# A cross-network tower: nine copies of each chunk's fields in DRAM, read back in runs of several fields

**Profile.** How to read it: one execution, slowest core, us unless ns; L and a number is a source line. 1 busy time by engine, 2 the same in 40 slices (tenths; PEclk the granted TensorE clock), 3 DMA queues, 4 the chain that set the end, 5 groups by cost and what they waited for, 6 DMA issues and landing times.

```text
span 2546.5 us, 31591 instructions
## 1 busy us (share of the span) xinstructions
PE 2432.9 (96%) x7748; PEld 1445.1 (57%) x7748; DVE 2124.7 (83%) x1994; ACT 1192.2 (47%) x1422; POOL 1932.9 (76%) x1208
## 2 busy tenths in 40 slices
PE   3899999999999999999999999999999999999998
PEld 1356555555555555555555556655566555566564
DVE  3689887898978988799887898888897888878993
ACT  1155454454444455445454554454544554444552
POOL 7588886887868878688877888878886887865652
PEclk9899999999999999999999999999999999999998
DMA  7889997988979989788887888969988789879980
GB/s 203 207 213 212 207 213 165 219 209 202 224 168 214 222 205 213 179 209 207 219 209 182 211 210 205 223 161 223 220 207 192 194 214 208 208 175 223 213 188 0
DMA packets 295893, 507.69 MB, mean 199 GB/s; under 512 B 39371, under 2 KB 57195, under 8 KB 295419
## 3 DMA queue, kind: packets, MB, share of 16 engines
q1 hardware_dynamic: 275659, 500.06, 82.0%
q0 software_dynamic: 20000, 5.16, 1.8%
q10 hardware_dynamic: 16, 0.01, 0.0%
HBM read 496.83 MB, written 8.27 MB: 198 GB/s over the span
## 4 chain that ended last, share of the span: by engine, by line
PE 40%; POOL 24%; issue 16%; DMA 7%; SPq 7%; DVE 4%; ACT 1%; POOLq 0%; DVEq 0%; ACTq 0%
PE acc L813 21%; POOL prod_lo L467 15%; POOL emb L450 9%; PE acc L837 6%; PE acc L823 5%; PE acc L821 5%; DVE prod L599 3%; DMA ids_sb<-ids 3%; DMA x_dram<-h 2%; DMA x_rep<-x_dram 2%; SPq L386 2%; SPq L383 1%; SPq L373 1%; SPq L369 1%; ACT prod_hi L697 1%
## 5 line engine op out<-in xcount | busy, mean ns | idle before, releaser
L467 POOL TENSOR_TENSOR prod_lo<-prod,prod_hi 128x1024 fp32r<-128x1024 f32 x562 | 1331.6, 2384 | 416.0 <-ACT prod_hi L697 409.6
L599 DVE TENSOR_TENSOR prod<-x,x_rep 128x1024 f32<-128x1024 f32 x1152 | 1336.8, 1216 | 171.6 <-PE acc L837 82.1
L813 PE MATMUL acc<-prod,w_whole 128*128 128x512 f32 x2944 | 1404.1, 597 | 1.4 <-DVE prod L599 0.9
L697 ACT CAST prod_hi<-prod 128x1024 fp32r<-128x1024 f32 x562 | 589.1, 1048 | 559.6 <-DVE prod L599 423.5
L813 PEld LDWEIGHTS acc<-prod,w_whole 128*128 128x128 f32 x2944 | 558.9, 191 | 426.3 <-issue 349.4
L837 PE MATMUL acc<-prod_lo,w_hi 128*128 128x512 f32 x1316 | 637.8, 554 | 40.5 <-POOL prod_lo L467 40.2
L450 POOL DMA_INDIRECT emb<-table,ids_sb x585 | 556.8, 952 | 137.9 <-issue 117.3
L821 PE MATMUL acc<-prod_hi,w_hi 128*128 128x512 f32 x1316 | 591.1, 449 | 30.0 <-ACT prod_hi L697 29.2
L823 PE MATMUL acc<-prod_hi,w_lo 128*128 128x512 f32 x1316 | 521.7, 396 | 0.0
L837 PEld LDWEIGHTS acc<-prod_lo,w_hi 128*128 128x128 f32 x1316 | 244.9, 189 | 298.5 <-issue 211.6
L821 PEld LDWEIGHTS acc<-prod_hi,w_hi 128*128 128x128 f32 x1316 | 248.0, 188 | 147.9 <-issue 58.2
(11 more groups left out here) (46 smaller groups left out, 647.3 us busy)
## 6 DMA issues: line engine op xcount, KB each, us to landing
x_rep<-x_dram SPq DMA_DIRECT2D x576, 512.0 KB, 12.1
shifts<-x_dram SPq DMA_DIRECT2D x384, 256.0 KB, 3.7
x_rep<-x_dram SPq DMA_DIRECT2D x64, 384.0 KB, 10.3
own_last_sb<-x_dram SPq DMA_DIRECT2D x64, 256.0 KB
shifts<-x_dram SPq DMA_DIRECT2D x256, 64.0 KB
own_sb<-x_dram SPq DMA_DIRECT2D x64, 256.0 KB, 4.0
emb<-table,ids_sb POOLq DMA_INDIRECT x585
x_rep<-x_dram SPq DMA_DIRECT2D x64, 128.0 KB, 11.4
```

Source lines behind the costliest of these rows:

```text
L467: nc.gpsimd.tensor_tensor(prod_lo[:, p:p + 2, :], prod[:, p:p + 2, :], prod_hi[:, hi:hi + 2, :].bitcast(f32), ALU.subtract).then_inc(pool_ ...
L599: nc.vector.tensor_tensor(to, x.unsqueeze(1).to_broadcast([128, n, COLS]), operand, ALU.mult).then_inc(prod_ready, 1)
L697: nc.scalar.copy(prod_hi[:, hi:hi + 2, :], src).then_inc(hi_ready, 1)
L813: last = nc.tensor.matmul(z, w_whole[:, k, :], prod[:, ring + i, :], start=first and i == 0, stop=final and i == len(g.tiles) - 1)
```

**Timings so far.**

| what | before |
|---|---|
| median of 3 runs | 2545.12 us (2542.76 to 2548.52) |
| profiled execution, its own time / span | 2548.28 / 2546.5 us |
| TensorE busy | 2432.9 us, 96% |
| VectorE busy | 2124.7 us, 83% |
| GpSimd busy | 1932.9 us, 76% |
| ScalarE busy | 1192.2 us, 47% |
| SyncE's DMA queue | 500.06 MB, 82.0% of 16 engines' span |
| HBM read / written | 496.83 / 8.27 MB |

**Computes.**

```python
e = jnp.stack([tbl_0[ids[:, 0]], ..., tbl_38[ids[:, 38]]], axis=1)    # 2048 x 39 x 16
x0 = xk = e
for W, b in ((w0, b0), (w1, b1), (w2, b2)):                            # W: 39 x (39, 64, 64) x 128
    z = relu(einsum('bhd,bkd,hks->bsd', x0, xk, W) + b[None, :, None])
    # layers 0 and 1: the first 64 of s go on as xk, the last 64 go out; layer 2: all go out
logit = concatenate(direct, axis=1).sum(-1)                            # 2048 x 256
h = concatenate([logit, dense_ctx], axis=1)
y = relu(relu(h @ W_top1 + b_top1) @ W_top2 + b_top2) @ W_top3
```

**Change tried.** The DRAM tensor holds a chunk's 39 fields nine times in a row, and nine fields more, where it held them once and a part of them again. Each store writes a source row to all nine places. For layers 1 and 2, partitions 4i to 4i + 3 of tile t read field 11i + t (modulo 39), so that a load of four tiles reads 8 KB in a run; the weights' rows are permuted in the host's layout to fit. The five shift tiles of layer 0 come with one transfer of 10 KB runs in place of five. The columns of a chunk are now ordered half, sample, dim within the half. For the first chunk, two copies are stored, then layer 0's loads are issued, then the other seven copies are stored, and the loads for layer 1 wait for all of them. The ids of a block are fetched at other steps, and the wait for the output's store moves.

```diff
-AGAIN = 24
-X0_ROWS = 1 + FIELDS + AGAIN
+STRIDE, STRIDES = 11, 32
+REPEATS, MORE = 9, 9
+X0_ROWS = REPEATS * FIELDS + MORE
...
-FIRST_TURNS, FIRST_TURNS_AT = {0: 1, 3: 2, 6: 3}, {0: 1, 5: 2, 9: 3}
+FIRST_TURNS, FIRST_TURNS_AT = {0: 1, 3: 2, 8: 3}, {0: 1, 5: 2, 13: 3}
...
+        def fields_from(chunk, field, outer, inner, n=1):
+            base = x0_dram[bass.ds(chunk, 1), field:1 + field, :]
+            return bass.AP(base.tensor, base.offset, [[outer[0] * COLS, outer[1]],
+                                                      [inner[0] * COLS, inner[1]], [1, n * COLS]])
...
+            for b in (1, 2):
+                sp.dma_start(ids_sb[:, b % 2, :], ids[b * ROWS:(b + 1) * ROWS, :]).then_inc(ids_loaded[b % 2], 16)
...
             def store_x0(b):
                 sp.wait_ge(turned_taken, TURNS * (b + 1))
                 sp.sem_inc(waited, 1)
-                base = x0_dram[bass.ds(b * PER_BLOCK, 1), 1:2, :]
-                for row, fields in ((0, FIELDS), (FIELDS, AGAIN)):
-                    to = bass.AP(base.tensor, base.offset + row * COLS,
-                                 [[COLS // 2, 2 * fields], [X0_ROWS * COLS, PER_BLOCK], [1, COLS // 2]])
-                    sp.dma_start(to, x0_sb[0:2 * fields].rearrange("p (c n) -> p c n", c=PER_BLOCK)
+                base = x0_dram[bass.ds(b * PER_BLOCK, 1), 0:1, :]
+                chunks = x0_sb.rearrange("p (c n) -> p c n", c=PER_BLOCK)
+                for c in range(PER_BLOCK):
+                    to = bass.AP(base.tensor, base.offset + c * X0_ROWS * COLS,
+                                 [[COLS // 2, 2 * FIELDS], [FIELDS * COLS, REPEATS], [1, COLS // 2]])
+                    sp.dma_start(to, chunks[:, c:c + 1, :].to_broadcast([2 * FIELDS, REPEATS, COLS // 2])
                                  ).then_inc(x0_stored, 16)
-            def store_first_x0(c):
+                to = bass.AP(base.tensor, base.offset + REPEATS * FIELDS * COLS,
+                             [[COLS // 2, 2 * MORE], [X0_ROWS * COLS, PER_BLOCK], [1, COLS // 2]])
+                sp.dma_start(to, chunks[0:2 * MORE]).then_inc(x0_stored, 16)
...
+            def store_first_x0(c, repeats=range(REPEATS)):
                 if c < PER_BLOCK - 1:
-                    sp.wait_ge(first_turned_taken, c + 1)
+                    sp.wait_ge(first_turned_taken, TURNS * (c + 1))
                     signal = first_stored[c]
                 else:
                     sp.wait_ge(turned_taken, TURNS)
                     signal = x0_stored
                 sp.sem_inc(waited, 1)
-                halves = first_x0_sb.rearrange("p c f g b -> p c (f g) b")
+                fours = first_x0_sb[c].rearrange("p (f n) -> p f n", f=4)
                 base = x0_dram[c:c + 1, 0:1, :]
-                for row, p, half, n in ((0, 0, 0, 8), (FIELDS + HALF_GATHERS, 0, 1, 4), (FIELDS + 1, DIM, 0, 1)):
-                    rows = HALF_GATHERS * DIM - p
-                    to = bass.AP(base.tensor, base.offset + row * COLS,
-                                 [[SAMPLES, rows], [HALF_GATHERS * COLS, n], [1, SAMPLES]])
-                    sp.dma_start(to, halves[p:, c, half:half + n, :]).then_inc(signal, 16)
+                start, n = base.offset + repeats.start * FIELDS * COLS, len(repeats)
+                for four in range(4):
+                    row, p = max(FIRST_GATHERS * four - 1, 0), 0 if four else 2
+                    to = bass.AP(base.tensor, start + row * COLS,
+                                 [[COLS // 2, 2 * FIRST_GATHERS - p], [FIELDS * COLS, n], [1, COLS // 2]])
+                    sp.dma_start(to, fours[p:, four:four + 1, :].to_broadcast([2 * FIRST_GATHERS - p, n, COLS // 2])
+                                 ).then_inc(signal, 16)
+                if repeats.stop == REPEATS:
+                    to = bass.AP(base.tensor, base.offset + REPEATS * FIELDS * COLS, [[COLS // 2, 2 * MORE], [1, COLS // 2]])
+                    sp.dma_start(to, fours[2:2 + 2 * MORE, 0, :]).then_inc(signal, 16)
...
+                    sp.wait_ge(first_stored[rel], 16 * (4 if rel == 0 else FIRST_STORES))
...
+                for r in range(4 if section is FIRST and rel == 0 else 3):
                     sp.dma_start(shifts[32 * r:32 * (r + 1), SHORT_0, :],
                                  fields_from(c, 48, (1, 4), (1, 8))).then_inc(last_loaded, 16)
                 sp.dma_start(own_sb[:], fields_from(c, 0, (1, 32), (0, 4))).then_inc(own_loaded, 16)
-                for t in range(SHIFTS_0):
-                    sp.dma_start(shifts[:, t, :], fields_from(c, 4 * t, (1, 32), (1, 4))
-                                 ).then_inc(shifts_loaded[t // 2], 16)
+                sp.dma_start(tiles_to(shifts, slice(0, 128), 0, SHIFTS_0),
+                             fields_from(c, 0, (1, 32), (SHIFTS_0, 4), SHIFTS_0)).then_inc(shifts_loaded, 16)
...
-                sp.dma_start(x0_rep[0:KEPT, at:at + 4, :],
-                             fields_from(c, 8 * k, (0, KEPT), (2, 4))).then_inc(loaded, 16)
                 n = 3 if k == 4 else 4
-                sp.dma_start(x0_rep[KEPT:128, at:at + n, :],
-                             fields_from(c, 8 * k + 1, (0, KEPT), (2, n))).then_inc(loaded, 16)
+                sp.dma_start(tiles_to(x0_rep, slice(0, 128), at, n),
+                             fields_from(c, 4 * k, (STRIDE, STRIDES), (0, 128 // STRIDES), n)).then_inc(loaded, 16)
                 if k == 4:
-                    sp.dma_start(x0_rep[KEPT:128, at + 3, :],
-                                 fields_from(c, FIELDS - 1, (0, KEPT), (0, 1))).then_inc(loaded, 16)
-            def used(section, j, rel, tiles):
-                groups = section.find(2, rel).groups
-                return Counts(section, j).groups + max(g.n for g in groups if set(g.tiles) & set(tiles)) + 1
+                    for half in range(2):
+                        sp.dma_start(x0_rep[KEPT * half:KEPT * (half + 1), at + 3, :],
+                                     fields_from(c, TILES - 1, (STRIDE, STRIDES // 2), (0, 128 // STRIDES))
+                                     ).then_inc(loaded, 16)
...
+            store_first_x0(0, range(2))
             load_layer0(FIRST, None, 0)
+            store_first_x0(0, range(2, REPEATS))
             sp.wait_ge(weights_ready, 1)
+            sp.sem_inc(waited, 1)
+            sp.wait_ge(first_stored[0], 16 * (4 + FIRST_STORES))
...
-                if section is LOOP and rel % PER_BLOCK == 2:
-                    r = rel // PER_BLOCK % 2
-                    load_ids(2 * j + 2 + r, r, gathered_in(r, j + 1))
+                if section is LOOP and rel == 4:
+                    load_ids(2 * j + 3, 1, gathered_in(1, j + 1))
+                if section is LOOP and rel == 8:
+                    load_ids(2 * j + 4, 0, gathered_in(0, j + 2))
...
-                    direct[:, rel % 2, :, :].rearrange("p w (d b) -> p w b d", d=DIM),
-                    AX.X, ALU.add).then_inc(reduced, 1)
+                    direct[:, rel % 2, :, :].rearrange("p w (h b q) -> p w b h q", h=2, q=DIM // 2),
+                    AX.XY, ALU.add).then_inc(reduced, 1)
...
             def take_first_turned(c):
-                source = first_turned[:, 0:8 * SAMPLES].rearrange("p (g f b) -> p f g b", g=2, f=4)
-                act.wait_ge(first_turned_ready if c < PER_BLOCK - 1 else turned_ready,
-                            c + 1 if c < PER_BLOCK - 1 else TURNS)
-                copy = nc.scalar.copy(first_x0_sb[:, c], source)
-                if c < PER_BLOCK - 1:
-                    copy.then_inc(first_turned_taken, 1)
-                else:
-                    copy.then_inc(turned_taken, TURNS)
+                for g in range(TURNS):
+                    if c < PER_BLOCK - 1:
+                        act.wait_ge(first_turned_ready, TURNS * c + g + 1)
+                    else:
+                        act.wait_ge(turned_ready, g + 1)
+                    to = first_x0_sb[c].rearrange("p (f b q) -> p q f b", f=4, b=SAMPLES)[:, 4 * g:4 * (g + 1)]
+                    nc.scalar.copy(to, first_turned[g].rearrange("p (q f b) -> p q f b", q=4, f=4)
+                                   ).then_inc(first_turned_taken if c < PER_BLOCK - 1 else turned_taken, 1)
...
+                if section is FIRST and p.n == 1:
+                    act.wait_ge(turned_taken, TURNS)
...
             def turn_first(c):
                 pe.wait_ge(first_gathered[c] if c < PER_BLOCK - 1 else gathered[0], FIRST_ROWS)
                 if c > 0:
-                    pe.wait_ge(first_turned_taken, c)
-                for g in range(2):
-                    at = c * FIRST_WIDTH + g * HALF_GATHERS * DIM
-                    last = nc.tensor.transpose(first_turned[:, g * ROWS:(g + 1) * ROWS],
-                                               emb[:, 0, at:at + HALF_GATHERS * DIM], eye_sb[:])
-                    if c == PER_BLOCK - 1:
-                        last.then_inc(turned_ready, 1)
-                if c < PER_BLOCK - 1:
-                    last.then_inc(first_turned_ready, 1)
```

(62 more changed lines are left out.)

**Predicted.** The prediction took transfers to bound the start and TensorE the kernel after it. It summed 2545 - 10 (start) - 18 (earlier ids) = 2517 us, with a range of 2492 to 2543 us.

**After the run.** Change in run time: -2.8%.

| what | before | after |
|---|---|---|
| median | 2544.51 us (2542.76 to 2548.52) | 2472.37 us (2469.24 to 2476.03) |
| ratio, 95% interval | | 0.972 (0.9703 to 0.9737) |
| span of the profiled execution | 2546.5 us | 2468.9 us |
| fields' queue: packets, MB, share of 16 engines | 275659, 500.06, 82.0% | 152830, 534.84, 60.1% |
| HBM written | 8.27 MB | 47.19 MB |

The kernel is 72 us faster, and the range began at 2492 us. These are the stretches of the kernel after, which answer to the earlier trace rows; columns are as there.

The account below looks back on a forecast made before the run.

Parts of the forecast that it names:

- longer runs would make the loads cheaper: Field loads: runs of 8 and 10 KB for 2 KB cut the loads' share by a fifth to a quarter.
- cheaper transfers would give nothing in the steady part: Steady part: TensorE bounds it, busy 587.92 of 600 us, so the loads' smaller share is off the path.
- capped the steady gain at about 46 us: From 160 to 2450 us: no transfer can give back more than about 2%, some 46 us over 2,290 us.
- 18 us from ids fetched earlier: Steady part: ids fetched up to two chunks earlier take away half of TensorE's waits for GpSimd's low parts, 18 us.
- 10 us for the start: Start: loads some 18 us less, seven more copies of three chunks return about 8, several issues go; 10 us less.
- The rival: Each block's 2.9 MB stores delay loads 2 to 3 us in 15 blocks, ids' gain lost: about 2,575 us; slower 0.11.

**Why the prediction was wrong: the loads were on the path all along, and what slowed them was half-filled transfers.**

**The main cause.** The kernel before loaded the field tiles of layers 1 and 2 (`x_rep`) in pairs of transfers, each into 64 of the 128 partitions. The change writes all 128 partitions in each four-tile load. That alone carries the gain: with the kernel before altered so that each of these loads writes two tiles in 128 partitions in place of four tiles in 64, and with its runs of 2 KB, its ids, its stores and its reduction as they were (the upper half of the partitions then holds other fields than the products need), the kernel took 2472.77 us against 2541.33 before (ratio 0.9725, 0.9698 to 0.9752). The whole change took 2472.37 against 2544.51 us (0.972, 0.9703 to 0.9737). In that altered kernel the queue moved the same 275659 packets and 500.06 MB in 65.7% of the engines' span in place of 82.0%. That is 16 x 2473.1 x 0.657 / 275659 = 0.094 us a packet, against 0.121. VectorE's waits for these loads fell from 121.3 to 14.0 us.

The Trainium skill, page "SBUF — State Buffer", section "Door 1: The DMA port swizzle (why `[64,N]` ≈ `[32,N]`)", says that partitions 0 to 63 reach 8 of the 16 ports by which transfers enter SBUF, and that 64 to 127 reach the other 8. Its section "Can I just issue two DMAs to hit both halves?" adds: "The only way to hit all 16 ports is one transfer spanning all 128 partitions." The trace agrees as to the effect: 206 GB/s at a share of 0.87 with half transfers, 210 GB/s at 0.70 with full ones. Ports themselves are not in the records.

**Step by step.**

- *The prediction held that longer runs would make the loads cheaper, because the weights had moved at 300 GB/s for a full DMA share and the fields at 225.* The share did fall, from 82.0% to 60.1%, near the fifth to a quarter that was forecast, but run length was the smaller part of it, so that the size fitted was luck. With the runs of the kernel after cut back to 2 KB it took 2479.56 us, and the share was 65.2%. In the comparison of the prediction the weights differed from the fields in at least two ways: their runs were long, and each of their transfers wrote all 128 partitions. The second was overlooked. Rows of the kernel before could have told them apart. From 34 to 38 us mostly layer 0's shift tiles moved, in 2 KB runs into 128 partitions, and from 40 to 48 us `x_rep`, in 2 KB runs into 64. The last two numbers are the DMA share, which can pass 1 in a short stretch, and GB/s:

```profile
34.00:38.00 4.00, 0.12 (x1) 0.15 (x1) 1.62 (x2) 1.60 (x2) 2.98 (x4) 1.00 0.98 306
40.00:48.00 8.00, 5.71 (x14) 2.51 (x12) 3.01 (x4) 2.35 (x4) 6.05 (x7) 1.00 1.07 222
```

VectorE does one reduction for each of the 64 chunks. Against the kernel with cut runs, the profile with the long ones has the first reduction 5.3 us earlier (at 110.1 in place of 115.4 us); between the first and the last reduction the kernel with cut runs was no slower than the whole change (2338.9 against 2339.7 us).
- *It held that cheaper transfers would give nothing in the steady part, being off the path there.* This step failed, and it is the one that put the time outside the range. Between the first and the last reduction the kernel gained 61.8 us of the 77.6 us between the two spans. With full transfers alone that part became 58.2 us shorter, and with a fifth of the queue's bytes left out in the loop of the kernel before, and nothing else changed (the products then use old fields), 56.6 us. TensorE's waits named GpSimd, because GpSimd was the last link before it. GpSimd's low parts waited for ScalarE's casts, and these waited for VectorE's products, among them `own_prod`, which itself waited 96.3 us for `x_rep`. These are two links of the kernel before (us in total, times, longest):

```profile
POOL prod_lo L467 <- ACT prod_hi L697: 409.6, 131, 21.5
ACT prod_hi L697 <- DVE own_prod L599: 179.9, 101, 19.5
```

With full transfers alone the casts' wait for `own_prod` was a third of that, and TensorE's wait for low parts, 40.2 us before, was down to 11.8:

```profile
ACT prod_hi L693 <- DVE own_prod L595: 50.7, 60, 13.2
PE acc L833 <- POOL prod_lo L463: 11.8, 7, 1.9
```

- *It capped the steady gain at about 46 us, TensorE's idle time from 160 to 2450 us.* The cap was too low. TensorE was busy for 2246.25 us with 7250 instructions there before, 309.8 ns each, and after, from 160 to 2372.5 us, for 2202.73 us with 7196, 306.1 ns each. Over 7250 instructions these 3.7 ns are 27 us that stood inside the busy time, beside 34 us of idle time that went (43.8 to 9.8). About 10 of the 27 us were the clock's. Six times in that stretch of the kernel before TensorE paused for 1.8 to 2.5 us for a low part, and soon after the pause its granted clock stood at 0.50, that is 1.2 GHz, for a short while in which it was busy throughout. One of the six, the pause and the stretch behind it (the clock is the third number from the end):

```profile
904.28 0.73 PE L837 MATMUL acc<-prod_lo,w_hi 128*128 128x512 f32 x2 [2.01 <-POOL prod_lo L467]
...
905.70:909.20 3.50, 3.50 (x7) 1.25 (x6) 3.39 (x4) 0.78 (x1) 3.50 (x3) 0.51 0.86 253
```

Six such stretches are some 20 us at half the clock, which costs about 10 us by this estimate. In the kernel after, and with full transfers alone, the granted clock was 1.00 all through. What filled the other 17 us was not separated.
- *It took 18 us from ids fetched earlier, as half of TensorE's 40.2 us of waits for low parts.* Half is 20, and the gain did not come: done alone in the kernel before, this gave a ratio of 0.9991 (0.9978 to 1.0004). The 18.20 us read from the chain was the flight of one transfer, mostly behind other work of GpSimd, and not a wait. GpSimd's waits for ids in the kernel before were 8.9 us in all, none above 1.9:

```profile
POOL ids_sb L460 <- DMA ids_sb<-ids: 8.9, 7, 1.9
```

- *It took 10 us for the start.* The first reduction began 9.7 us earlier, so the size was right, in part by luck: with full transfers alone, and 2 KB runs, it began 15.2 us earlier, and in the kernel after with its runs cut to 2 KB, the nine copies included, 4.4 us earlier. No run took the copies out alone.
- *The rival, loads held up behind 2.9 MB of stores at once, did not come.* In the kernel after VectorE waited for `x_rep` for 4.0 us in all. SyncE's waits for a block's stores to land fell, from 185.6 us in 15 times to this row:

```profile
SPq L379 <- DMA x_dram<-h: 90.1, 15, 6.5
```

**What to carry to other kernels.**

When a load is split in two because its halves want different data, try to split it by columns or by tiles, so that each transfer writes all 128 partitions; here that was worth 2.7% of the time. Choose the layout of the weights so that this is possible. A wait that is put down to one engine says only who came last: follow that engine's own inputs to their transfers before calling a transfer off the path, above all where the DMA share is as high as here (0.87). And compare the instructions that TensorE runs in equal stretches (1901 against 1952 in 600 us here), since its busy time can hide part of what it loses: six pauses of about 2 us were each followed here by a lower clock.

**What the runs showed that was not expected.**

**TensorE's clock stayed up longer at the end, and why is open.** The change orders a chunk's columns so that the last reduction takes 1.22 us, not 1.86. Before, TensorE sat idle for 2.68 us until it ended, and the top network then ran at a granted clock of 0.50, that is 1.2 GHz. These are stretches of the end, before:

```profile
2512.00:2523.10 11.10, 8.50 (x27) 4.67 (x25) 3.77 (x4) 0.69 (x1) 0.88 (x1) 1.00 0.00 0
2523.10:2524.50 1.40, 1.32 (x4) 0.82 (x4) 0.03 (x1) 0.00 (x0) 0.00 (x0) 0.70 0.00 0
2524.50:2536.00 11.50, 10.94 (x21) 5.52 (x20) 0.00 (x0) 0.53 (x2) 0.00 (x0) 0.50 0.00 0
```

and after, where the idle time was 2.03 us and the clock stayed at 2.4 GHz through these stretches (0.83 in the 9.9 us that follow):

```profile
2440.00:2451.10 11.10, 9.07 (x29) 5.10 (x29) 2.40 (x2) 0.69 (x1) 0.06 (x1) 1.00 0.00 0
2451.10:2452.50 1.40, 1.40 (x6) 0.97 (x6) 0.00 (x0) 0.00 (x0) 0.00 (x0) 1.00 0.00 0
2452.50:2459.00 6.50, 5.41 (x20) 2.91 (x18) 0.00 (x0) 1.05 (x3) 0.00 (x0) 1.00 0.00 0
```

From the last reduction's start to the end, the five profiled kernels with the long reduction took 23.6 to 25.3 us, the one with full transfers alone among them (0.51 from 2451.2 to 2461 us); the kernel after and the one with cut runs took 19.1. But the kernel after with its loads split into transfers of 32 partitions has the short reduction and the same 2.03 us of idle time, and it took 24.6 us, at 0.50 too:

```profile
2880.20:2891.00 10.80, 10.11 (x20) 5.02 (x19) 0.00 (x0) 0.65 (x2) 0.00 (x0) 0.50 0.00 0
```

So the short reduction alone does not keep the clock up. These are single executions, and no run changed the reduction alone; the 6.1 us at the end are not shown to be its gain.

**The same loads in transfers of 32 partitions were slower still.** With long runs and each load split into four transfers of 32 partitions, the kernel took 2898.36 us, and the DMA share from 800 to 1400 us was 0.57 while VectorE waited 593 us for x_rep in all. The Trainium skill, page "DMA: Bandwidth & Descriptors", section "Why a DMA increments its semaphore by 16 and not by 1", says that a transfer uses the largest number of engines up to 16 that divides the slowest dimension of both sides. Here the source's slowest dimension was 8 in the transfers of four tiles, so by that rule 8 engines worked on each; a share near one half fits it. No run changed that dimension alone.
